# Dividing the value sums of two-slot heads behind the second minimum of the beat

## What was changed

In a half beat VectorE takes the slot's minimum first and then works through that half beat's list. The division of a pair of two-slot heads stood in the list of half 0, between the minima of slot 0 and slot 1 of the beat that runs beside it. It now goes into the list of half 1, behind the minimum of slot 1 and the small reduction. Divisions of heads that share a beat stay where they were, as do those behind the last beat. TensorE's and ScalarE's lists are unchanged.

```diff
                 if key[0] == "PV" and self.beats[key[1]][4] == 1:
                     self.act.setdefault((k, half), []).append(key)
-                if key[0] in ("OP", "FF", "PV", "BO"):
+                if key[0] == "PV" and self.beats[key[1]][4] == 1 and k < self.N:
+
+                    self.dve.setdefault((k, 1), []).append(key)
+                elif key[0] in ("OP", "FF", "PV", "BO"):
                     self.dve.setdefault((k, half), []).append(key)
```

## The computation

```python
# x: (16, 2048, 1024) f32; 16 heads of 64
x = x + attn(layernorm(x))     # qkv projection, rope, causal softmax, values, w_out, b_out
x = x + ffn(layernorm(x))      # complex product with unfolded W_real, W_imag (512 x 512 each)

# in attn
scores = einsum('bhtd,bhsd->bhts', q, k) / sqrt(64)
scores = where(causal, scores, -inf)
probs  = softmax(scores)
out    = einsum('bhts,bhsd->bhtd', probs, v)
```

## The kernel as it stood

| what | before |
|---|---|
| median of 3 runs | 1799.53 us (1799.3 to 1815.39) |
| profiled execution, its time | 1802.54 us |
| profiled execution, span of the slowest core (core 4) | 1801.0 us |
| TensorE matmul busy | 1329.2 us (74%) |
| VectorE busy | 1022.8 us (57%) |
| ScalarE busy | 1042.7 us (58%) |
| GpSimd busy | 686.9 us (38%) |
| chain that ended last | PE 32%, issue 15%, DMA 14%, POOL 13%, DVE 11%, ACT 11% |

### One profiled run, no edit

The page is one execution under the profiler, slowest core; times in us unless marked ns, Lnnn a source line. Parts: engine busy times, 40 slices in busy tenths (PEclk is TensorE's granted clock), DMA queues, the critical chain, the costliest instruction groups (busy, mean ns, idle before and its releaser), DMA issues.

```text
span 1801.0 us, 32979 instructions; the slowest of 8 cores (1772.9 to 1801.0 us)
## 1 busy us (share of the span) xinstructions
PE 1329.2 (74%) x9750; PEld 636.5 (35%) x9872; DVE 1022.8 (57%) x1930; ACT 1042.7 (58%) x1836; POOL 686.9 (38%) x737
## 2 busy tenths in 40 slices
PE   3377686747767566758788888886887788788875
PEld 2243343323333232324333433443343334333332
DVE  4155575736565554546565676566767564666652
ACT  3675574736565665546655556666766665555542
POOL 2544487856344314224224305344544437000000
PEclk9688788878887767879889999998888868889898
DMA  8169895957698567757757786989879986555741
GB/s 212 49 123 151 134 147 111 164 96 125 125 162 139 127 123 128 126 116 136 131 107 136 144 169 124 138 151 147 146 129 151 139 150 133 115 127 123 160 109 59
DMA packets 637067, 237.74 MB, mean 132 GB/s; under 512 B 610656, under 2 KB 618848, under 8 KB 636896
## 3 DMA queue, kind: packets, MB, share of 16 engines
q1 hardware_dynamic: 608496, 161.62, 53.0%
q0 software_dynamic: 28400, 74.02, 18.7%
HBM read 65.69 MB, written 16.78 MB: 46 GB/s over the span
## 4 chain that ended last, share of the span: by engine, by line
PE 32%; issue 15%; DMA 14%; POOL 13%; DVE 11%; ACT 11%; SPq 3%; ACTq 0%; DVEq 0%; POOLq 0%
PE gb L664 7%; DMA ptS<-pS 7%; PE gb L732 5%; DVE mnS L807 5%; PE sc L644 5%; PE gb L718 4%; ACT pS L944 4%; DMA xr<-x 3%; PE gb L706 3%; PE gb L675 3%; DVE lnS L860 2%; POOL stg L1096 2%; DMA wS<-wg 2%; POOL eoF L1091 2%; SPq L606 2%
## 5 line engine op out<-in xcount | busy, mean ns | idle before, releaser
L944 ACT ACTIVATE pS<-sc,mnS 128x1024 bf16<-128x1024 f32 (+7 forms) x768 | 648.9, 866 | 500.0 <-DVE mnS L811 209.7
L807 DVE TENSOR_REDUCE mnS<-sc 128x1 f32<-128x1024 f32 (+7 forms) x640 | 627.4, 993 | 238.0 <-PE sc L652 145.6
L644 PE MATMUL sc<-kS,qS 64*128 64x512 bf16 (+3 forms) x1280 | 372.2, 379 | 85.7 <-ACT pS L944 84.5
L664 PE MATMUL gb<-xT,wS 128*128 128x512 bf16 x952 | 281.6, 446 | 104.7 <-DMA wS<-wg 48.0
L1087 POOL TENSOR_TENSOR eoT<-eoF,s 128x512 f32<-128x512 f32 x64 | 73.9, 1155 | 541.6 <-ACT eoF L981 539.9
L706 PE MATMUL gb<-vS,ptS 128*128 128x65 bf16 x4352 | 189.7, 202 | 66.7 <-DMA ptS<-pS 31.4
L706 PEld LDWEIGHTS gb<-vS,ptS 128*128 128x128 bf16 x4352 | 166.1, 103 | 139.3 <-issue 139.1
L664 PEld LDWEIGHTS gb<-xT,wS 128*128 128x128 bf16 x1024 | 106.4, 111 | 235.4 <-issue 170.3
L644 PEld LDWEIGHTS sc<-kS,qS 64*128 64x128 bf16 x1280 | 79.6, 95 | 260.0 <-issue 234.3
L732 PE MATMUL gb<-wtS,x2T 128*128 128x512 bf16 x491 | 135.0, 423 | 48.0 <-ACT x2T L1014 35.7
L981 ACT ACTIVATE eoF<-gb,bcolsS 128x512 f32<-128x512 f32 x128 | 87.5, 686 | 124.0 <-PE gb L664 70.7
(11 more groups left out here) (61 smaller groups left out, 1445.1 us busy)
## 6 DMA issues: line engine op xcount, KB each, us to landing
xr<-x POOLq DMA_DIRECT2D x48, 512.0 KB, 5.0
y<-xr POOLq DMA_DIRECT2D x32, 512.0 KB, 3.5
wS<-wg POOLq DMA_DIRECT2D x64, 192.0 KB, 8.5
qS<-stg POOLq DMA_DIRECT2D x64, 128.0 KB, 3.1
kS<-stg POOLq DMA_DIRECT2D x64, 128.0 KB, 3.2
xr<-x SPq DMA_DIRECT2D x11, 512.0 KB, 7.2
ptS<-pS SPq DMA_TRANSPOSE x352, 4.2
ptS<-x SPq DMA_DIRECT2D x5, 512.0 KB, 9.6
```

What stands on the lines that cost most here:

```text
L644: mm = e.matmul(sc[0:128, o + c0:o + c0 + cw], q3[r0:r0 + 64, tt // 4, h // 2, 128 * (tt % 4):128 * (tt % 4) + 128], k3[r0:r0 + 64, (4 * s ...
L664: mm = e.matmul(bank[0:128, 0:SPW], w3[:, c, c0:c0 + 128], xT3[:, c, SPW * sp:SPW * sp + SPW], start=(c == 0), stop=(c == 7))
L807: e.tensor_reduce(m[:, i:i + 1], sc[0:128, slot(sl):slot(sl) + w], AX.X, ALU.min).then_inc(s_min, 1)
L944: e.activation(out=pS[k % NP].ap()[:, at:at + w], in_=sc[0:128, slot(sl) + col:slot(sl) + col + w], func=AF.Exp, scale=-1.0, bias=m[:, mc: ...
```

## Forecast, written ahead of the run

The prediction took VectorE's order, not scores, to bound the spot it read. Minus 35 us of idle and plus 15 us of bank waits summed to minus 20 us: 1780 us, 1756 to 1810 us in 8 of 10.

## Timing with the edit

New time over old: 1.0472, so slower.

| | before | after |
|---|---|---|
| median, runs beside each other (4 each) | 1807.46 us (1799.3 to 1838.18) | 1891.7 us (1883.14 to 1896.62) |
| ratio | | 1.0472, 95% interval 1.0405 to 1.054 |
| profiled execution, span of the slowest core | 1801.0 us | 1888.3 us (core 0) |
| mean span of the eight cores | 1789.2 us | 1875.4 us |

The kernel became 4.7% slower. Some executions of any eight-core kernel are disturbed and some per cent longer; the ratios leave them out, which is why a median beside one can differ from the median of another table.

The account below looks back on a forecast made before the run.

Parts of the forecast that it names:

- the division frees its PSUM bank about 1 us later: At the moved divisions: bank release delayed by the second minimum's 0.81 us and the small reduction; plus 15 us in all.
- The pair that the prediction read: Pair of beats where VectorE idles 0.28 us for partS, then divides 0.89 us; second minimum forecast about 1.0 us earlier.
- some 15 such waits made 1 us longer: TensorE's waits for the division's bank release: some 15 made 1 us longer by the move, plus 15 us.
- 28.8 us in 9 waits: TensorE's existing waits for the division's release, in 9 transposes of layer-normed rows, taken as basis for the added waits.
- half of 70 us: VectorE's partS idle: 0.55 us for each of 128 divisions gives 70 us, about half on the chain, minus 35 us.
- The strongest way to the other side: TensorE holds next scores behind late banks: 64 of 128 divisions cost 1.0 us, against 35 saved; about 1829 us.

## Looking back

### Why the prediction was wrong

**The main cause.** Forecast were 1780 us, measured were 1892. The change keeps a PSUM bank from TensorE. PSUM is the memory that TensorE's results go to. The division of a two-slot pair releases one of the only two banks that all fills share (value sums, projections, transposes, output projection and feed-forward, which stand between the scores), and TensorE works its list in order, so a late release stops everything behind it, the next scores too. TensorE's waits for the division rose from 44.8 to 174.4 us (mean of the eight cores, whole kernel), by 130 us, while the mean span of the cores rose by 86. The balance is TensorE's own: 130 us more of these waits, 37 more of busy time on the same matmuls, 81 less of its other waits, 86 in all. The proof is a kernel with the changed order in which ScalarE copies the sums out and so frees the bank: it took 0.998 of the time before (interval 0.996 to 1.001), against 1.047 for the change, although its divisions ended still later. Over the versions that moved different sets of divisions the time follows the waits: 58 us of them and 0.990 of the time before, 79 and 1.004, 114 and 1.021, 138 and 1.040, 174 and 1.047 with all.

**The step that failed: "the division frees its PSUM bank about 1 us later".** The prediction took the second minimum and the small reduction as all that comes ahead of the division. That holds only where the value sums are alone in their half beat. The division moved behind the rest of VectorE's list of that half beat, and behind scores that stand on TensorE behind that half beat's other fill: in the changed kernel the loads of those scores end 0.52 us after those of the value sums where nothing stands between them, and 2.29 us after them behind a projection or a transpose (medians). From the end of the value sums to the end of the division, the median went from 2.76 to 3.27 us where nothing else stood there (71 divisions), from 2.70 to 4.71 beside a projection or a transpose (37), and from 1.91 to 6.85 beside an output projection or feed-forward (18), whose add and row statistics VectorE does first. The pair that the prediction read was one of the 71, the mild kind, and stood for all; there the lag went from 1.86 to 2.77 us, by the 0.9 us that it had read.

**The second size that failed: "some 15 such waits made 1 us longer".** The prediction took 28.8 us in 9 waits, one line of the view; all lines together had 48.0 us in 26 on that core. The waits went from 26 to 69 a core, and the 130 us they brought are nearly nine times the 15 put for them. The last of the three kinds alone went from 2 to 62 us; with just those 18 divisions put back the ratio was 1.021 instead of 1.047. With the 37 put back as well it was 0.990: the 37 cost 3.1 points of the time, the 18 2.6.

**The gain was there, but smaller than put.** VectorE's wait for partS, the scaled first partial sums that ScalarE hands it for the division, fell from 149 to 15 us as the mean of the cores, so the idle time was removed as forecast. The prediction booked half of 70 us for it. Much of it returned as waits for scores, which rose from 276 to 427 us, partly since TensorE was late. With the division moved only at the 71 places with no other fill beside the value sums, the kernel took 0.990 of the time before (0.987 to 0.994): about 17 us (0.96% of 1805). Where the bank is freed by ScalarE's copy, moving the division took 11 us off the mean span of the cores (1803.2 to 1792.1, one profiled execution each).

**The strongest way to the other side named the right mechanism.** It had TensorE held with the next scores behind a late bank, and put 1829 us on it; the time was 1892 us. It too took 1.0 us for each late release, where the median lag at the crowded half beats rose by 2.0 and 4.9 us, and it counted 35 us as saved.

**The clock added to it.** The windows view of core 4, row tiles 8 to 15 of sequence 0's last head group, before and then after (stretch, length; busy us and instructions of TensorE, its loads, VectorE, ScalarE, GpSimd; granted clock; DMA share, GB/s):

```profile
748.00:934.00 186.00, 137.85 (x914) 62.33 (x928) 105.49 (x202) 104.71 (x191) 40.95 (x47) 0.83 0.66 126
```

```profile
751.00:959.00 208.00, 151.95 (x934) 65.66 (x934) 106.54 (x205) 106.86 (x193) 40.94 (x47) 0.79 0.53 112
```

The trace of the kernel before lacks 20 of this stretch's 934 matmuls, so its busy time is a little low. The mean granted clock of this stretch fell from 0.83 to 0.79, of the whole kernel from 0.843 to 0.825 (mean of the cores). In one place of the changed kernel seven matmuls took 1.67 us at a granted clock of 1.00, the 2.4 GHz level, and seven of the same shape behind a 4.44 us wait for the division took 3.15 us at 0.50, the 1.2 GHz level. Such falls are in the kernel before too: at the same place seven matmuls took 3.19 us at 0.50, behind a 3.43 us wait for ScalarE and the value sums. The Trainium skill, "TensorE: Matmul & The Clock Gate", in the section "A second HAM failure mode: psum-queue depth-cycling", tells of a kernel whose TensorE idled briefly between groups of matmuls as it cycled through PSUM banks and so swung between its two clock levels; the fall of the mean granted clock here agrees. The 37 us of extra busy time came with the waits and went with them: in the kernel where ScalarE frees the bank the clock was 0.845 and the busy time that of before. No run separates the two.

### What to carry to other kernels

An instruction that releases a shared buffer is priced by who waits for the release, not by the engine that runs it. Before moving it back in its engine's queue, list everything that it falls behind, also what those items wait for on other engines, at the crowded places and not only at the typical one. Where such a move is wanted, apply it only where nothing but the intended item is passed (0.990 here, against 1.047 for all), or let another engine free the buffer early.

### What the runs showed of the hardware

The division in SBUF was slower than the same division in PSUM. VectorE's add of 128x130 f32, from the source view: minimum, median and maximum in ns, of the kernel before and of the one with ScalarE's copy and the division behind:

```profile
L829 DVE TENSOR_TENSOR gb<-gb,partS x128: 291/301/302, 164.0 to 1738.7; 128x130 f32<-128x130 f32 x128
```

```profile
L834 DVE TENSOR_TENSOR partS<-partS x128: 284/296/1304, 166.2 to 1741.3; 128x130 f32<-128x130 f32 x128
```

With one operand in PSUM it never took over 302 ns, the 62 adds that overlapped a GpSimd instruction included; with both in SBUF it took up to 1304, 477 in the mean. The 61 adds that overlapped no GpSimd instruction had a median of 295 ns and none was over 296; the 67 that overlapped one had a median of 628. Of these 67, 16 overlapped nothing but GpSimd's issuing of DMAs, and none of them was over 296 either; the 51 that overlapped its arithmetic had a median of 761. The multiply behaved alike, and VectorE's busy time rose from 1023 to 1065 us. The Trainium skill, "SBUF — State Buffer", section "SBUF: two separate sides", says that a VectorE instruction with two SBUF inputs and a GpSimd instruction that reads SBUF lock each other out of a shared port pair; the durations agree. So freeing a PSUM bank by a copy had a price on VectorE too, beside the copy's 37 us on ScalarE, whose busy time rose from 1043 to 1059 us.
